# A two-layer perceiver block: one online pass in place of two over the first cross-attention

**Trace summary.** One profiled execution on the slowest core, in us unless ns is written; L12 is line 12 of the kernel. 1 busy time (PEld: TensorE's weight loads), 2 busy tenths in 40 slices (PEclk: granted clock), 3 DMA queues, 4 the chain that ended last, 5 costly groups with the idle time before them and its releaser, 6 DMA issues.

```text
span 988.8 us, 20914 instructions
## 1 busy us (share of the span) xinstructions
PE 855.5 (87%) x7266; PEld 647.7 (66%) x7269; DVE 506.8 (51%) x954; ACT 475.2 (48%) x526; POOL 195.1 (20%) x230
## 2 busy tenths in 40 slices
PE   2899989779999999999999885799599999999745
PEld 1666656557777777777776664655378888788523
DVE  4799877822122222222224202389467877887372
ACT  1677777546667666666665562310033323333121
POOL 3100002031111001111115900224012232221000
PEclk9999999979999999999999895999799999999875
DMA  8562221516656655555565512320000000000000
GB/s 224 116 201 62 56 56 38 112 38 151 151 114 146 140 132 132 132 132 130 134 144 111 113 47 83 123 76 12 1 13 18 18 13 17 18 15 10 0 1 6
DMA packets 44952, 79.94 MB, mean 81 GB/s; under 512 B 11825, under 2 KB 26866, under 8 KB 44786
## 3 DMA queue, kind: packets, MB, share of 16 engines
q1 hardware_dynamic: 41778, 69.83, 29.4%
q0 software_dynamic: 3136, 9.64, 3.7%
HBM read 39.98 MB, written 0.13 MB: 41 GB/s over the span
## 4 chain that ended last, share of the span: by engine, by line
PE 54%; issue 15%; SPq 10%; DMA 8%; DVE 7%; ACT 4%; DVEq 1%; POOL 0%; ACTq 0%; POOLq 0%
SPq L313 10%; PE ps L1580 9%; PE ps L1303 7%; DMA ks<-khl 7%; PE ps L1365 6%; PE ps L1588 5%; PE ps L1377 4%; PE ps L1601 4%; PE ps L1346 4%; PE ps L1581 2%; DVE ks L835 1%; PE ps L1356 1%; DMA bk<-in_bk 1%; ACT pr L569 1%; PE ps L1558 1%
## 5 line engine op out<-in xcount | busy, mean ns | idle before, releaser
L621 ACT ACTIVATE pr<-ps 128x1024 f32<-128x1024 f32 x196 | 200.0, 1026 | 128.0 <-DVEq L1007 127.9
L1365 PE MATMUL ps<-qs,ks 128*128 128x256 f32 x784 | 147.1, 311 | 17.8 <-DMA ks<-khl 13.2
L1365 PEld LDWEIGHTS ps<-qs,ks 128*128 128x128 f32 x784 | 106.9, 192 | 60.4 <-issue 35.0
L1303 PE MATMUL ps<-ks 128*128 128x448 f32 x448 | 119.3, 394 | 16.1 <-DVE ks L835 5.1
L1377 PE MATMUL ps<-pr,v 128*17 128x128 f32 x3136 | 124.9, 277 | 0.2 <-ACT pr L621 0.2
L846 DVE CUSTOM_DVE_ANT_0 pr<-ps,pr 128x896 f32<-128x896 f32 x112 | 118.8, 1087 | 6.0 <-issue 4.3
L569 ACT ACTIVATE pr<-ps 128x896 f32<-128x896 f32 x112 | 101.6, 918 | 39.6 <-PE ps L1303 36.0
L886 DVE SCALAR_TENSOR_TENSOR khl<-ps,bk,khl 128x448 fp32r<-128x448 f32 x52 | 35.6, 684 | 151.7 <-ACT khl L595 151.7
L1303 PEld LDWEIGHTS ps<-ks 128*128 128x128 f32 x448 | 77.6, 192 | 53.1 <-DVE cm L846 28.0
L1580 PE MATMUL ps<-ks,ct 128*128 128x512 f32 x352 | 98.1, 400 | 2.7 <-issue 2.4
L948 DVE COPY v<-ps 128x256 f32<-128x256 f32 x91 | 38.6, 425 | 115.1 <-PE ps L1356 115.1
(11 more groups left out here) (264 smaller groups left out, 1070.4 us busy)
## 6 DMA issues: line engine op xcount, KB each, us to landing
ks<-khl SPq DMA_DIRECT2D x168, 224.0 KB, 4.8
ct<-in_ctxT POOLq DMA_DIRECT2D x14, 448.0 KB, 4.1
raw<-in_ctxT SPq DMA_DIRECT2D x14, 448.0 KB, 3.7
raw<-in_ctxT SPq DMA_DIRECT2D x28, 224.0 KB, 4.2
ct<-in_ctxT POOLq DMA_DIRECT2D x14, 224.0 KB, 4.5
ffw<-in_mask_q SPq DMA_DIRECT2D x1, 1568.0 KB, 14.1
raw<-in_ctxT SPq DMA_DIRECT2D x12, 128.0 KB, 2.2
raw<-in_ctxT SPq DMA_DIRECT2D x22, 64.0 KB, 1.8
```

Of the source, the lines that this page charges most:

```text
L621: nc.scalar.activation(pr[:, (HALVES * b + u) % 4, :], bank(2 * (u % 2), 2), ACT.Exp).then_inc(S["e0_exp"], 1)
L1303: last = mm(ps[:, at + n, 0:NB], qn[:, h, :], kn[buf][:, 1 if kind == "above" else 0, t, n * NB:(n + 1) * NB], start=True, stop=True)
L1365: last = mm(ps[:, 2 * z + k // 2, (k % 2) * 256:(k % 2) * 256 + 256], ks_v[:, b, gg, t * P:(t + 1) * P], qs[:, gg * 256:gg * 256 + 256], s ...
```

**Starting point.**

| what | value |
|---|---|
| median of 3 runs | 990.12 us (989.29 to 990.26) |
| profiled execution | 990.59 us, span 988.8 us |
| TensorE matmul busy | 855.5 us (87%) |
| VectorE busy | 506.8 us (51%) |
| ScalarE busy | 475.2 us (48%) |
| GpSimd busy | 195.1 us (20%) |
| mean granted TensorE clock | 0.944 |

**Computes.**

```python
# layer 0, cross-attention
q = (query @ Wq + bq).reshape(B, Nq, H, D).transpose(0, 2, 1, 3)
k = (key_value @ Wk + bk).reshape(B, Nkv, H, D).transpose(0, 2, 1, 3)
v = (key_value @ Wv + bv).reshape(B, Nkv, H, D).transpose(0, 2, 1, 3)
attn = jnp.einsum('bhqd,bhkd->bhqk', q, k) * scale
attn = jnp.clip(attn, -CLAMP, CLAMP)          # CLAMP = 10000
attn = jax.nn.softmax(attn, axis=-1)
x = jnp.einsum('bhqk,bhkd->bqhd', attn, v).reshape(B, Nq, Cq)
return x @ Wo + bo
...
# layer 0, feed-forward
def _quantize(W):
    gamma = jnp.mean(jnp.abs(W))
    return jnp.clip(jnp.round(W / (gamma + EPS)), -1.0, 1.0)
h = jax.nn.relu(jnp.einsum('bsd,fd->bsf', x, _quantize(W1)) + b1)
out = jnp.einsum('bsf,df->bsd', h, _quantize(W2)) + b2
```

**Modification.** Layer 0 goes over the context once. For chunk c+1, while chunk c is scored and weighed, 32 products of 32 rows by 448 columns (one head and half a chunk each) give approximate scores in one of three rotating banks, and VectorE reduces each to its maximum. The running maxima are put on diagonals (half by GpSimd, half by VectorE), one product each turns them into a quarter of the row of the stacked queries, and a factor for each head and query, the exponential of old less new maximum, rescales the sum in bank 4. The flag for clipping is found in every chunk, and the row is spread by DMA through DRAM. The sums of the feed-forward weights move from ScalarE to VectorE, in the last chunk; one of GpSimd's powers comes between the ternary weights. In layer 1 the group loops of TensorE and VectorE are nested by quarters, the first split comes earlier, and fewer warming products stand ahead of the groups and six before the turn.

```diff
-WARM_UP = 14
+WARM_UP = 4
+TURN_WARM = 6
...
+LIST = [["K0", "F", "K1", "S", "K2", "K3", "W", "m", "m", "m", "V0", "V1", "m", "m", "V2", "V3", "m", "m"]]
+LIST += [["S", "m", "m", "m", "W", "m", "m"]] * 5
+LIST += [["W", "R0", "R1", "V4", "V5", "V6", "R2", "R3", "L", "", "", "S"]]
...
+def use_bank(n):
+    return 5 + n % BANKS
...
 (SyncE)
+            def spread_max(c):
...
+                sp.dma_start(rows_d, qs[96:97, :].bitcast(F32)).then_inc(S["e0_row_out"], 16)
...
+                load(nm[:, :], rows_d.partition_broadcast(P).rearrange("p o n -> p (o n)"), "e0_nm")
...
 (GpSimd)
+            def spread_half(c, b):
...
+                nc.gpsimd.tensor_tensor(dm[:, :, :, :].rearrange("p k j q -> p (k j) q"),
+                                        ident.unsqueeze(1).to_broadcast([P, 8, T]),
+                                        mr[:, b, 0:8].bitcast(F32).unsqueeze(2).to_broadcast([P, 8, T]), ALU.mult
+                                        ).then_inc(S["e0_dm_half"], 1)
...
                 pool.wait_ge(S["tern"], 3 * n + 3)
+                if n == 1:
+                    power(rstd[:, :], expo[:, 0:1])
...
 (ScalarE)
-            def above_base(s, h):
...
-                nc.scalar.activation(stage[:, h % SLOTS], ps[:, at:at + 2, 0:NB], ACT.Relu
...
-                        nc.scalar.activation(scrap, ffw[:, 2048 * k:2048 * k + 2048], ACT.Abs,
-                                             accum_out=wsum[:, k:k + 1]).then_inc(S["wsum"], 1)
...
+            def max_row(c, i):
+
+                act.wait_ge(S["e0_row"], 4 * c + i + 1)
+                nc.scalar.copy(qs[96:P, 512 * i:512 * i + 512], ps[96:P, bank_of("R", i), :]).then_inc(S["e0_top"], 1)
...
+                nc.scalar.activation(fb, fall[:, :].unsqueeze(2).to_broadcast([P, H, 32]), ACT.Exp
+                                     ).then_inc(S["e0_spread"], 1)
...
+                nc.scalar.copy(fs, ps[:, bank_of("F", 0), :]).then_inc(S["e0_factor_sb"], 1)
...
 (VectorE)
-            def head_max(s, buf, h, order=FULL):
...
-                nc.vector.tensor_tensor_reduce(
-                    out=stage[:, h % SLOTS], in0=ps[:, at:at + 2, 0:NB], in1=stage[:, h % SLOTS],
...
+            def unit_max(c, m, n):
...
+                dve.wait_ge(S["e0_head"], UNITS * c + m + 1)
+                V.tensor_reduce(cu2[:, h, half:half + 1], ps[:, use_bank(n), 0:NB], AX_X, ALU.max
+                                ).then_inc(S["e0_red"], 1)
...
+            def rescale(c):
+
+                dve.wait_ge(S["e0_factor_sb"], c + 1)
+                dve.wait_ge(S["e0_pv"], HALVES * c + 14)
+                V.tensor_tensor(ps[:, 4, :], ps[:, 4, :], fs, ALU.mult).then_inc(S["e0_scaled"], 1)
...
+                    if c == NCH - 1 and t == 0:
+                        dve.wait_ge(S["ld_ffw"], 32)
+                        for k in range(2):
+                            V.tensor_reduce(wsum[:, k:k + 1], ffw[:, 2048 * k:2048 * k + 2048], AX_X, ALU.add,
+                                            apply_absolute_value=True).then_inc(S["wsum"], 1)
...
 (TensorE)
+            def unit_scores(c, m, n):
+
+                t, r, e, half, h = unit_of(m)
+                if m % 16 == 0:
+                    pe.wait_ge(S["e0_khi"], 4 * c + 2 * t + 2)
+                part = slice(32 * r, 32 * r + 32)
+                mm(ps[:, use_bank(n), 0:NB], qp[part, t, e, :], khl[part, 0, t, half * NB:(half + 1) * NB],
+                   start=True, stop=True).then_inc(S["e0_head"], 1)
+
+            def minus_max_row(c, i, n):
...
+                mm(ps[:, use_bank(n), :], nsel[:, :], dm[:, i % 2, :, :].rearrange("p j q -> p (j q)"),
+                   start=True, stop=True).then_inc(S["e0_row"], 1)
...
+            def tile(c, b, count, t, ones=2):
+
+                for z in range(2):
+                    if t == 0:
+                        pe.wait_ge(S["ks_ones"], ones)
+                        pe.wait_ge(S[f"e0_keys{b}"], 192 * count)
+                        pe.wait_ge(S["e0_top"], 4 * c + 2 * z + 2)
+                    scores0(c, b, 2 * t + z)
...
+            with pe.Fori(0, QUARTERS) as n1:
+                with pe.If(ngroups - 4 * n1 > 0):
+                    with pe.Fori(0, 2) as n0:
...
+            pe.wait_ge(S["m1_merge"], ngroups + 1)
+            for _ in range(TURN_WARM):
+                mm(ps[:, 4, :], zero[:, 0:P], zero[:, :], start=True, stop=True)
```

More of the change, by code:

```diff
@@ L73, with steps, bank_of, user_before @@
 PAIRS = [(W_AH, X_AH), (W_AL, X_AH), (W_AH, X_AL), (W_BH, X_B), (W_BL, X_B)]
[L77 to L80, removed]
-TURNS = ["x0", "o0", "x1", "x2", "x3", "x4", "o4", "x5"]
[L90 to L109, removed]
+LIST = [["K0", "F", "K1", "S", "K2", "K3", "W", "m", "m", "m", "V0", "V1", "m", "m", "V2", "V3", "m", "m"]]
+LIST += [["S", "m", "m", "m", "W", "m", "m"]] * 5
+LIST += [["W", "R0", "R1", "V4", "V5", "V6", "R2", "R3", "L", "", "", "S"]]
+UNITS = 2 * H
+def steps():
+    out, n, m = [], 0, 0
+    for items in LIST:
+        row = []
+        for item in items:
+            if item in ("S", "W"):
+                row.append((item, 0, None))
+                continue
+            kind, i = item[:1], int(item[1:] or 0)
+            if kind == "m":
+                i, m = m, m + 1
+            if kind:
+                row.append((kind, i, n))
+            n += 1
+        out.append(row)
+    return out, n
+STEPS, USES = steps()
+BANKS = 3
+USED_BY = {n: (kind, i) for row in STEPS for kind, i, n in row if n is not None}
+assert USES % BANKS == 0
+def use_bank(n):
+    return 5 + n % BANKS
+def bank_of(kind, i):
+    return use_bank(next(n for n, use in USED_BY.items() if use == (kind, i)))
+def user_before(n):
+    at = n - BANKS
+    while at % USES not in USED_BY:
+        at -= BANKS
+    kind, i = USED_BY[at % USES]
+    return kind, i, at < 0
+def unit_of(m):
+    t, r, e, n = m // 16, m % 4, m // 4 % 2, m // 8 % 2
+    return t, r, e, n, 8 * t + 2 * r + e
+TURNS = ["x0", "o0", "x1", "x2", "x3", "x4", "o4", "x5"]
 def turn(tag):
@@ L252, in perceiver @@
         ctx_t = a["ctxT"]
+        rows_d = nc.dram_tensor("maxima", (1, HQ), F32, kind="Internal").ap()
         block = ctx.enter_context(nc.Block())
@@ L317, in _ @@
-            load_sum0(0)
-            with sp.Fori(0, NCH - 2, 2) as c:
-                for b in range(2):
[L320 to L324, removed]
+            load_sum0(2)
+            spread_max(0)
+            with sp.Fori(0, NCH - 4, 2) as c:
+                for b in range(2):
+                    stack_keys(c + b + 1, 1 - b)
+                    load_sum0(c + b + 3)
+                    spread_max(c + b + 1)
@@ new lines, in _ @@
+            for c in range(NCH - 4, NCH - 1):
+                stack_keys(c + 1, (c + 1) % 2)
+                if c == NCH - 4:
+                    sp.wait_ge(S["mask_any"], 1)
+                    load(ffw1, a["W1T"].rearrange("(k p) n -> p k n", k=2), "ld_ffw")
+                    load(ffw2, a["W2T"].rearrange("(k p) n -> p k n", k=8), "ld_ffw")
+                if c + 3 < NCH:
+                    load_sum0(c + 3)
+                spread_max(c + 1)
+            sp.wait_ge(S["e0_nm"], 16 * NCH)
@@ L607, in _, with value_tile @@
-            act.wait_ge(S["m0_proj"], 4 * NSUP + 4)
-            split_hi0(1, 1)
-            act.wait_ge(S["m0_row"], 1)
-            nc.scalar.copy(qs[96:P, :], bank(0, 4)[96:P, :]).then_inc(S["qs_max"], 1)
-            for k in range(2):
-                act.wait_ge(S["nm_row"], k + 1)
-                nc.scalar.copy(nm[:, 1024 * k:1024 * k + 1024], bank(2 * k, 2)).then_inc(S["nm"], 1)
-            def chunk0(c, b, i2, keys, split):
-                for u in range(HALVES):
+            def value_tile(c, b, t):
+                act.wait_ge(S["e0_vproj"], TPC * c + t + 1)
+                nc.scalar.copy(v17_v[:, b, t, :, 0:D0],
+                               ps[:, bank_of("V", t), 0:C].rearrange("p (h d) -> p h d", h=H)).then_inc(S["e0_v"], 1)
@@ new lines, in factor_copy @@
+            def factor_copy(c):
+                act.wait_ge(S["e0_factor"], c + 1)
+                act.wait_ge(S["e0_scaled"], c)
+                nc.scalar.copy(fs, ps[:, bank_of("F", 0), :]).then_inc(S["e0_factor_sb"], 1)
+            act.wait_ge(S["e0_raw"], 48)
+            nc.scalar.copy(ct[:, 0, X_AH, :], raw[:, 0, :])
+            nc.scalar.copy(ct[:, 0, X_B, :], raw[:, 1, :]).then_inc(S["e0_hi"], 1)
+            for i in range(4):
+                key_block_hi(0, i)
+            act.wait_ge(S["v_ones"], 2)
@@ new lines, in _, with exponentials @@
+            for t in range(4):
+                value_tile(0, 0, t)
+            act.wait_ge(S["e0_raw"], 96)
+            nc.scalar.copy(ct[:, 1, X_AH, :], raw[:, 0, :])
+            nc.scalar.copy(ct[:, 1, X_B, :], raw[:, 1, :]).then_inc(S["e0_hi"], 1)
+            for i in range(2):
+                max_row(0, i)
+            for t in range(4, TPC):
+                value_tile(0, 0, t)
+            for i in range(2, 4):
+                max_row(0, i)
```

(237 more changed lines are left out.)

604 lines of the change are left out of this document (200 added, 404 removed).

**Estimate beforehand.** TensorE was taken to bound the kernel where the change acts most. From 990 us, 62 less in layer 0, 10 more for ternary weights, 6 less in layer 1 and 5 more for VectorE waits made about 936; predicted 935, range 912 to 962.

**Outcome.** The edit saved 6.1% of the run time.

The changed kernel takes 928.5 us (928.02 to 930.27) against 989.7 us (988.52 to 990.26) measured beside it, a ratio of 0.9386 with a 95% interval of 0.937 to 0.9403. That is 61 us less; 935 us was predicted, in a range of 912 to 962.

A forecast was written before the change was run, and what follows sets the result against it.

The forecast's parts named there:

- The main mechanism: Layer 0: removing the first pass and adding its score products to a TensorE-bound single pass saves 62 us.
- the sum: Whole kernel: 990 - 62 + 10 - 6 + 5 makes about 936 us.
- The price of the maxima in a chunk: Layer 0's single pass: added score products, row products, factors, flag and row wait bring a chunk from 26.4 to 35 us.
- The row products, the factors and the flag: Each chunk of the single pass: four row products, four factor products and the flag add 1.5 us.
- The wait for the copied rows: Each chunk of the single pass: waiting for the copied rows adds about 0.7 us.
- VectorE in a chunk: Single pass: 32 reductions are 22 us, with the other steps about 30, so VectorE stays just under the 35 us chunk.
- The start: Layer 0: the first chunk's keys, maxima and rows end near 52 us.
- The step that failed: Ends of chunks: VectorE steps caught behind GpSimd may cost another 1 us in some chunks, 5 in all.
- The last chunk: End of layer 0: the last chunk, without preparation, takes 18 us.
- Back to the ternary weights: After layer 0: GpSimd's ternary work ends about 27 us later, some 10 us after the feed-forward would want it.
- Layer 1: Layer 1 gains about 6 us from warming for the turn, halved copies and fewer empty iterations.
- The feared outcome: Single pass: each reduction holds up TensorE, a chunk costs 40 us, the kernel about 1001 us; slower given 0.05.

**Why the prediction was right, and which terms were off.**

The main cause: the change replaces a pass that ended at 212.9 us by a first chunk's preparation that ends at 58.0 us, and pays 8.1 us in each chunk that prepares the next (34.5 us against 26.4). That is 155 us off and 94 us back, 60.8 us off at the end of layer 0's attention, of the 61 us that the kernel got faster (989.7 to 928.5 us). Thirteen chunks pay 105 us; the last one, which prepares nothing, took about 19 us instead of 26.4, and the old pass lasted 375.2 us, 5.6 more than 14 times 26.4.

The main mechanism was right, some of its steps were not. The closeness of 935 to 928.5 us is in part luck, as terms were off both ways; and the terms of the sum add up to 937 us, where it says 936.

- **The price of the maxima in a chunk: 35 us predicted, 34.5 measured.** The reason given, that TensorE's own time sets the chunk and not the 32 reductions on VectorE, was right for the larger part: with reductions of 64 instead of 448 columns (0.22 instead of 0.62 us each) a chunk still took 32.7 us, and the kernel 898.8 us. But the reductions cost 1.8 us a chunk, which the sum did not hold; with the products narrowed too, a chunk took 31.0 us and the kernel 875.3 us. The row products, the factors and the flag were put at 1.5 us and took 1.1, 0.9 and 0.4, together 2.4. The sum came out because three other terms were too dear in it. The wait for the copied rows is 0.2 us, not 0.7. A unit, one of the 32 added products, was put at 0.2 us and costs 0.16 when nothing waits, 1.3 us less a chunk. And the 3.2 us in 100 that TensorE waited for the stacked keys' transfers in the old pass, 0.8 us a chunk, are gone in the longer chunk. With these terms a chunk would take 35.1 us; the 0.6 us to the measured 34.5 stay open. The unit is cheaper because neighbours in different row groups overlap: they start about 3 ns apart, and two take 0.40 us as three do. With neighbours put into the same rows three took 0.60 us, a chunk 35.25 us and the kernel 937.2 us. The Trainium skill, in "TensorE: Matmul & The Clock Gate", Part 3, says that matmuls in distinct row groups run concurrently, and states a speedup of 3.07 for four of 32 rows. The direction agrees; here three took 0.40 us against 0.60 in the same rows, a factor of 1.5, and two gained nothing.
- **VectorE in a chunk: about 30 us busy predicted, 23.7 measured.** A reduction takes 0.62 us, not 0.65 to 0.7, and the other steps add 4 us, not 8. VectorE is busy for 69% of the chunk and still holds TensorE up: once a chunk, where it has merged the first half's maxima, the chain of waits runs through it for 3.3 us.
- **The start: 52 us predicted, 58.0 measured.** The step that failed put the cost of VectorE waiting for GpSimd at the ends of later chunks, 5 us in all. Those were clean: from 200 to 300 us the 8-column steps took 0.17 us. The waits were in the first chunk, where GpSimd's memset of 6.2 us and its mask additions of 8.7 us held steps of 0.17 us for 5.2, 3.3 and 1.7 us. With GpSimd made to wait there, layer 0 ended 7.6 us earlier (519.7 against 527.3 us) and the kernel took 919.3 us, 9 us less, so this cost is nearly twice the term. As the sum held 5 us for it in the wrong place, it was only 1 us short for the two together.
- **The last chunk: 18 us predicted, about 19 measured.** With the start and the 13 chunks this puts the finished sum at 527.3 us, where 525 was predicted.
- **Back to the ternary weights: 10 us predicted, 3.1 measured.** This is the term that missed most, and it accounts for most of the distance to 928.5 us. GpSimd's ternary work ended at 552.0 us, 24.7 us after the finished sum and not 27. The larger error was what it was compared with: the normalisation ahead of the feed-forward wants its power 21.7 us after the finished sum (609.8 against 588.1 us in the trace before), not 17. The mechanism was right, and the early power is what keeps it small: put behind all ternary weights it brought the kernel to 943.9 us, 15 us more, of which the trace shows 13.9 on this path. What the sum did not hold is the clock behind the wait: the two runs of 32 products that follow took 6.4 and 6.1 us at a granted clock of 0.58 and 0.61, against 5.5 us each at 0.68 and 0.69 before.
- **Layer 1: 6 us predicted, 5.5 measured from its first reduction to the end, but one reason was wrong.** The nested loops gave 2.8 us (3.3 us instead of 6.1 for the eleven empty groups; with the loops flat the kernel took 931.5 us, but that difference lies within the spread of its runs), and the row copied in halves 2.2 us: the last pass's first scores come 6.6 us after the start of the turn instead of 8.9. The warming was predicted to shorten the turn, and did not: its 32 products took 6.09 us after and 5.95 us before. TensorE had stood idle for 3.6 us when the six warming products began at 646.3 us; they took 2.7 us at a granted clock of 0.50, the low level (1.2 GHz), and ended 1.2 us ahead of the turn. The turn itself ran at a granted clock of 0.59, against 0.61 before, where TensorE had stood idle for 10.4 us. No run leaves the warming out of the changed kernel, so what it gives there stays open.
- **The feared outcome.** A chunk of 40 us, from TensorE held up by each reduction, did not come: TensorE was busy 98% of the time from 200 to 300 us, and VectorE 71%.

The weight sums on VectorE were not undone alone, nor the earlier split and the fewer warming products ahead of the groups of layer 1. In the trace the weight sums take 4.5 us on VectorE in the last chunk, TensorE waits 1.0 us for them, and the threshold made from them lets GpSimd start at 518.4 us, 8.9 us ahead of the finished sum.

**What to carry to other kernels.**

An extra pass over the data costs its whole length; the same products and reductions laid into the gaps of a pass that another engine bounds cost only what they add to that engine. So price the added work on the bounding engine, product by product, and then look in the chunk for the one place where the engine that reads the products falls behind. When work moves later, compare the new finish with the moment the consumer wants it, read off the old trace, and place small instructions of an in-order engine before the long ones that do not need them.

**What the runs showed of the hardware.**

- Some short VectorE instructions stand still while GpSimd works. An 8-column maximum took 3.29 us beside GpSimd's additions and 0.17 with GpSimd idle; a cast of 512 columns took 6.09 us beside a memset, 2.18 beside a subtraction, and 0.43 with GpSimd idle. A subtraction of two SBUF operands (L896) took 0.69 us right inside the memset, so it was not held by that, while the cast and the scalar operation were; beside GpSimd's subtraction it took 2.44 us:

```profile
16.53 2.44 DVE L896 TENSOR_TENSOR dm<-v,qp 128x512 fp32r<-128x512 f32 x1
```

  The Trainium skill, in "SBUF — State Buffer", section "Who interferes with whom", puts it as a lock: a VectorE instruction in a two-port mode contends with any GpSimd instruction, one with two SBUF inputs only with one that reads SBUF. By that rule L896 goes free beside a memset and L926, with two inputs, is held by the additions; the trace agrees on both.
- Products of 32 rows and 448 columns cost 0.20 us each in the same rows. In different rows they start about 3 ns apart, and a run of two and a run of three both take 0.40 us. A run of two or three with 64 columns in place of 448 still took 0.23 us.
- Six warming products, 2.7 us of work that ended 1.2 us ahead of the turn, did not make its 32 products faster than in the kernel before, which had no such warming: 6.09 us against 5.95, at granted clocks of 0.59 and 0.61.
